# A graph layer and a mixture-of-experts layer in one kernel: the opening stage, the block ends of the graph stage and the projection stage are rewritten

## What was changed

- Opening stage: `x` comes in four parts of 4, 6, 8 and 8 tiles, tables and weights between them; the moments and roots of a part are taken inside the loop. The loop is unrolled, with two buffers each for the turned rows, squares, norms and turned results; the engines work with lags of up to two blocks where they were up to four. The normalized rows go to `H1` at once, and POOL no longer copies them.
- Graph stage, block ends: POOL adds the normalized rows to X1 in the opening stage. The shares are 3 operations where they were 5. The blend is done by DVE in six operations on 128 x 128, at five places of the next block; ACT and POOL have no part in it. The moments are taken in two portions, the first ahead of the last block's blend, and both roots from one variance.
- Projection stage: unrolled, two buffers; the norm moves from DVE to ACT; the turn of the first block can start after the last exp of the graph stage.
- The constant rows of `Qs` and `Ks` are filled by DMA where POOL filled them by memset; the stacks go in three parts (blocks 0-3, 4-7, 8-12) where there were two, and each part is waited for when it is first needed.

The diff, cut to its core:

```diff
...
@@ -161,19 +163,20 @@
         blank = sb("blank", [P, ROW], F16)
 
         stat = sb("stat", [P, 8, NT], F32)
-        bias = sb("bias", [P, 2], F32)
+        bias = sb("bias", [P, 3], F32)
         unused = sb("unused", [P, 20], F32)
         nb_ = sb("nb", [P, 2, C], F32)
         tb = sb("tb", [P, BT], F32)
         tmp = sb("tmp", [P, 4096], F32)
-        sq, qn = tmp[:, 0:512], tmp[:, 512:1024]
-        ra, rb, qr = tmp[:, 0:512], tmp[:, 512:1024], tmp[:, 1024:1536]
+        sq = [tmp[:, 512 * k:512 * k + 512] for k in range(2)]
+        qn = [tmp[:, 1024 + 512 * k:1536 + 512 * k] for k in range(2)]
+        h_turned = [tmp[:, 2048 + BT * k:2048 + BT * k + BT] for k in range(2)]
+        nb_ffn = [tmp[:, BT * k:BT * k + BT].rearrange("p (t c) -> p t c", t=2) for k in range(2)]
+        tb_ffn = [tmp[:, 512 + BT * k:512 + BT * k + BT] for k in range(2)]
+        ra, rb, qr = ([tmp[:, at + 512 * k:at + 512 * k + 512] for k in range(2)] for at in (1024, 2048, 3072))
         Eg = [tmp[:, 1024 + 512 * k:1536 + 512 * k] for k in range(2)]
         Em = [tmp[:, 2048 + 512 * k:2560 + 512 * k] for k in range(3)]
         g_halves = U[:, :, :].rearrange("p t c -> p (t c)").bitcast(F16)
-        u_flat = U[:, :, :].rearrange("p t c -> p (t c)")
-        g_scaled = u_flat[:, 2048:2560].rearrange("p (t a c) -> p t a c", t=2, a=2)
-        g_own = u_flat[:, 2560:2816].rearrange("p (t c) -> p t c", t=2)
         Gh = [g_halves[:, 1024 * k:1024 * k + 512] for k in range(GRING)]
         Gl = [g_halves[:, 1024 * k + 512:1024 * k + 1024] for k in range(GRING)]
         H16 = Qs[:, :, :, :].rearrange("p b h t -> p (b h t)")[:, 0:NT * HW16].rearrange("p (t c) -> p t c", t=NT)
...
@@ -385,12 +404,17 @@
 
         @block.sync
         def _(sp):
-            for k, (t0, t1) in enumerate(X_PARTS):
+            def load_x(k):
+                t0, t1 = X_PARTS[k]
                 sp.dma_start(X1[:, t0:t1, :], x[:, t0:t1, :]).then_inc(x_in[k], 16)
+            load_x(0)
             sp.dma_start(tab[:, :], tables).then_inc(tab_in, 16)
+            load_x(1)
             sp.dma_start(small[:, :], w_small).then_inc(small_in, 16)
-            sp.dma_start(tab16[:, :], tables16).then_inc(tab_in, 16)
-            sp.dma_start(places[:, :, :, 0], rows_at).then_inc(tab_in, 16)
+            load_x(2)
+            load_x(3)
+            sp.dma_start(tab16[:, :], tables16).then_inc(tab16_in, 16)
+            sp.dma_start(places[:, :, :, 0], rows_at).then_inc(tab16_in, 16)
             hj = NT // 2
 
             def load_adj(i, slot):
@@ -399,6 +423,13 @@
                     sp.dma_start(adj2[:, slot, k * hj:(k + 1) * hj, :],
                                  adj[i, :, k * hj:(k + 1) * hj, :]).then_inc(adj_in[k], 16)
             load_adj(0, 0)
+            sp.wait_ge(blank_ready, 1)
+            sp.dma_start(Ks[NH:32, :, :].rearrange("p g t -> p (g t)").rearrange("p (n c) -> p n c", c=2 * C),
+                         blank[NH:32, 0:2 * C].unsqueeze(1).to_broadcast([32 - NH, NKV * TP // (2 * C), 2 * C])
+                         ).then_inc(first_rows, 16)
+            sp.wait_ge(tab16_in, 32)
+            sp.dma_start(Ks[0:NH, :, :].rearrange("p g t -> p (g t)").rearrange("p (n c) -> p n c", c=C),
+                         ones16[0:NH, :].unsqueeze(1).to_broadcast([NH, NKV * TP // C, C])).then_inc(first_rows, 16)
             for k in range(2):
                 sp.wait_ge(adj_in[k], 16)
             load_adj(1, 1)
@@ -412,6 +443,10 @@
             sp.dma_start(rope_f, rope).then_inc(rope_in, 16)
 
 
+            sp.wait_ge(g_prop, NP)
+            sp.dma_start(Qs[0:32, :, :, :].rearrange("p b h t -> p (b h t)").rearrange("p (n c) -> p n c", c=2 * C),
+                         blank[0:32, 0:2 * C].unsqueeze(1).to_broadcast([32, NB * NH * BT // (2 * C), 2 * C])
+                         ).then_inc(first_rows, 16)
             for part, (b0, b1) in enumerate(STACKED):
                 sp.wait_ge(ql_done, b1)
                 sp.wait_ge(qh_done, b1)
@@ -469,61 +504,40 @@
             pool.memset(H16[:, :, C:C + 1], 1.0).then_inc(filled, 1)
             pool.memset(bias[:, 0:1], LN_EPS).then_inc(filled, 1)
             pool.memset(bias[:, 1:2], RMS_EPS).then_inc(filled, 1)
+            pool.memset(bias[:, 2:3], LN_EPS * RMS_EPS).then_inc(filled, 1)
             pool.memset(V[:, :, :, HD + 1:VM], 0.0).then_inc(filled, 1)
             pool.memset(V[:, :, :, HD:HD + 1], 1.0).then_inc(filled, 1)
 
-            def keep_h(i):
-
+            def split_h(i):
                 pool.wait_ge(norm_ready, i + 1)
-                pool.tensor_tensor(H1[:, bass.ts(i, 2), :], nb_[:, :, :],
-                                   ones.unsqueeze(1).to_broadcast([P, 2, C]), ALU.mult).then_inc(h_kept, 1)
-
-            def split_h(i):
-                pool.wait_ge(h_kept, i + 1)
-                pool.tensor_copy(H16[:, bass.ts(i, 2), 0:C], H1[:, bass.ts(i, 2), :]).then_inc(h_high, 1)
+                pool.tensor_copy(H16[:, 2 * i:2 * i + 2, 0:C], H1[:, 2 * i:2 * i + 2, :]).then_inc(h_high, 1)
                 pool.wait_ge(h_high, 2 * i + 1)
-                pool.tensor_tensor(H16[:, bass.ts(i, 2), C + 1:HW16], H1[:, bass.ts(i, 2), :],
-                                   H16[:, bass.ts(i, 2), 0:C], ALU.subtract).then_inc(h_high, 1)
+                pool.tensor_tensor(H16[:, 2 * i:2 * i + 2, C + 1:HW16], H1[:, 2 * i:2 * i + 2, :],
+                                   H16[:, 2 * i:2 * i + 2, 0:C], ALU.subtract).then_inc(h_high, 1)
+                pool.tensor_tensor(X1[:, 2 * i:2 * i + 2, :], X1[:, 2 * i:2 * i + 2, :], H1[:, 2 * i:2 * i + 2, :],
+                                   ALU.add).then_inc(x_kept, 1)
             pool.memset(blank[:, 0:2 * C], 0.0).then_inc(blank_ready, 1)
             pool.memset(blank[:, 2 * C:2 * C + 2].bitcast(I32), NOWHERE).then_inc(blank_ready, 1)
             pool.memset(blank[:, 2 * C + 2:ROW], 0.0).then_inc(blank_ready, 1)
-            pool.wait_ge(tab_in, 48)
             for i in range(NB):
-                keep_h(i)
                 split_h(i)
 
-            pool.memset(Ks[0:32, :, :], 0.0).then_inc(pool_step, 1)
-            pool.wait_ge(pool_step, 1)
-            pool.memset(Ks[0:NH, :, :], 1.0).then_inc(filled, 1)
-
-
-            def blend(i):
-                pool.wait_ge(shares_ready, i + 1)
-                pool.tensor_tensor(g_own, H1[:, 2 * i:2 * i + 2, :],
-                                   gs[:, 4:6].unsqueeze(2).to_broadcast([P, 2, C]), ALU.mult).then_inc(blend_step, 1)
-                pool.wait_ge(g_read, 2 * (i + 1))
-                for half in range(2):
-                    pool.wait_ge(blend_step, 3 * i + 1 + half)
-                    pool.tensor_tensor(g_own, g_own, g_scaled[:, :, half, :], ALU.add).then_inc(blend_step, 1)
-                pool.wait_ge(blend_step, 3 * i + 3)
-                pool.tensor_tensor(X1[:, 2 * i:2 * i + 2, :], X1[:, 2 * i:2 * i + 2, :], g_own,
-                                   ALU.add).then_inc(x1_done, 2)
-            for i in range(NB):
-                blend(i)
 
             def rope_add(i):
                 pool.wait_ge(rope_parts, i + 1)
-                wait(pool, qh_done, i)
-                pool.tensor_tensor(qr, ra, rb, ALU.add).then_inc(rope_sum, 1)
+                wait(pool, qh_done, i - 1)
+                pool.tensor_tensor(qr[i % 2], ra[i % 2], rb[i % 2], ALU.add).then_inc(rope_sum, 1)
 
             def q_low(i):
                 pool.wait_ge(qh_done, i + 1)
-                pool.tensor_tensor(QKl[:, :, bass.ts(i, BT)], qr.rearrange("p (a t) -> p a t", a=2),
-                                   QKh[:, :, bass.ts(i, BT)], ALU.subtract).then_inc(ql_done, 1)
-                pool.wait_ge(ql_done, i + 1)
-            skewed(pool, NB, [(1, q_low), (0, rope_add)])
-
-            pool.memset(Qs[0:32, :, :, :].rearrange("p b h t -> p (b h t)").bitcast(F32), 0.0).then_inc(filled, 1)
+                pool.tensor_tensor(QKl[:, :, i * BT:(i + 1) * BT], qr[i % 2].rearrange("p (a t) -> p a t", a=2),
+                                   QKh[:, :, i * BT:(i + 1) * BT], ALU.subtract).then_inc(ql_done, 1)
+            for i in range(NB + 1):
+                if i > 0:
+                    wait(pool, ql_done, i - 1)
+                    q_low(i - 1)
+                if i < NB:
+                    rope_add(i)
 
 
             def attention_out(b):
...
                 tables_loaded += 1
             load_table(ACT.Exp)
-            def result_scaled(i):
-                act.wait_ge(shares_ready, i + 1)
-                wait(act, x1_done, 2 * i)
-                for t in range(2):
-                    halves = ps[:, 4 + i % 2 * 2 + t, 0:2 * (C + 1)].rearrange("p (a c) -> p a c", a=2)[:, :, 0:C]
-                    act.activation(g_scaled[:, t, :, :], halves, ACT.Copy,
-                                   scale=gs[:, 2 + t:3 + t]).then_inc(g_read, 1)
-
             for m in range(NP):
                 g_exps(m)
                 if m > 0:
                     g_highs(m - 1)
```

(281 more changed lines are left out.)

67 lines of the change are left out of this document (43 added, 24 removed).

## What the kernel has to compute

```python
def gnn(f, adj, Wq, Wk):
    Qn = cos_normalize(f @ Wq.T); Kn = cos_normalize(f @ Wk.T)
    att = softmax(where(adj > 0, Kn @ Qn.T, -9e15), axis=1)
    prop = att @ f
    mask = (sum(adj, axis=1) > 0)[:, None]        # rows without a neighbour keep f
    prop = mask * prop + (1 - mask) * f
    return 0.5 * prop + 0.5 * f

def ffn(x):                                       # 4 heads of 32, 2 kv heads, causal, one sequence
    h = rmsnorm(x, ln1_w)
    q, k, v = rope(h @ wq.T), rope(h @ wk.T), h @ wv.T
    x = x + causal_attention(q, k, v) @ wo.T
    flat = rmsnorm(x, ln2_w)
    w = top2_of_8(softmax(flat @ router_w.T))     # mixture of 8 experts
    return x + sum(w[:, e] * (silu(flat @ w1[e].T) * (flat @ w3[e].T)) @ w2[e].T for e in range(8))

x = x + gnn(layernorm(x), adj, Wq, Wk)
x = x + ffn(layernorm(x))
```

## Where the time went without the edit

| | |
|---|---|
| time, median of 3 runs | 1054.78 us (1052.43 to 1055.07) |
| the profiled execution's own time | 1057.5 us |
| its span | 1055.7 us |
| busy: PE, DVE, ACT, POOL | 81%, 70%, 51%, 37% |
| share of the chain that ended last: PE, DVE, issue, POOL | 54%, 16%, 15%, 8% |
| opening stage, first matmul of the graph stage | 92.2 us |
| graph stage, last of its matmuls to the first turn of the projection stage | about 343 to 352.4 us |
| projection stage, last POOL step | 407.0 us |
| first exp of the attention | 420.4 us |
| expert weights W2 in use | 540.5 us |

### Its profile

How to read it: one execution, slowest core, us unless ns; L and a number is a source line. 1 busy time by engine, 2 the same in 40 slices (tenths; PEclk the granted TensorE clock), 3 DMA queues, 4 the chain that set the end, 5 groups by cost and what they waited for, 6 DMA issues and landing times.

```text
span 1055.7 us, 19037 instructions
## 1 busy us (share of the span) xinstructions
PE 856.5 (81%) x6268; PEld 526.8 (50%) x6268; DVE 734.0 (70%) x1469; ACT 540.8 (51%) x836; POOL 385.4 (37%) x422
## 2 busy tenths in 40 slices
PE   3546998999998583788979889999999995399991
PEld 2335887887877462333423433334343221288880
DVE  4566999999999792755647777777766221377773
ACT  1325887887887232145535434454455664266650
POOL 4360112112121365025432562544423434157672
PEclk9866999999999896898989999999999997599996
DMA  8100363453543014999930000100000000112215
GB/s 338 51 0 1 139 245 138 176 215 130 218 173 131 0 45 102 215 152 149 149 79 1 1 1 11 36 16 1 15 17 0 21 1 11 50 53 76 75 60 195
DMA packets 54504, 92.01 MB, mean 87 GB/s; under 512 B 4218, under 2 KB 46078, under 8 KB 50576
## 3 DMA queue, kind: packets, MB, share of 16 engines
q1 hardware_dynamic: 50640, 83.99, 30.0%
q0 software_dynamic: 3776, 6.88, 1.9%
HBM read 63.67 MB, written 24.27 MB: 83 GB/s over the span
## 4 chain that ended last, share of the span: by engine, by line
PE 54%; DVE 16%; issue 15%; POOL 8%; DMA 3%; ACT 3%; POOLq 0%; DVEq 0%; SPq 0%; ACTq 0%
PE ps L1436 12%; PE ps L1579 7%; PE ps L1415 7%; PE ps L1320 6%; PE ps L1383 5%; PE ps L1333 4%; DVE cm L1008 4%; DVE U L922 3%; PE ps L1591 3%; PE ps L1298 2%; PE ps L1335 2%; DMA half_bytes<-in_w 2%; POOL tmp L517 1%; POOL adj_bytes L548 1%; POOL U L540 1%
## 5 line engine op out<-in xcount | busy, mean ns | idle before, releaser
L1008 DVE TENSOR_REDUCE cm<-ps 128x2 f32<-128x512 f32 (+1 forms) x364 | 224.6, 667 | 113.9 <-PE ps L1383 112.7
L752 ACT ACTIVATE tmp<-ps 128x1024 f32<-128x1024 f32 (+1 forms) x182 | 180.1, 992 | 225.8 <-PE ps L1415 178.0
L1436 PE MATMUL ps<-tmp,V 128*64 128x512 f32 (+1 forms) x728 | 198.5, 624 | 17.7 <-ACT tmp L752 13.6
L1333 PE MATMUL ps<-Qs,U 128*128 128x257 f16 x676 | 131.7, 275 | 17.6 <-DVE U L922 17.4
L1320 PE MATMUL ps<-half_bytes 128*128 128x256 f16 x1014 | 140.5, 276 | 1.4 <-DVE half_bytes L906 1.4
L922 DVE TENSOR_TENSOR U<-tmp,U 128x512 f16<-128x512 f32 x169 | 133.0, 787 | 0.0
L915 DVE SCALAR_TENSOR_TENSOR tmp<-adj_bytes,tmp 128x512 f32<-128x512 int32 x169 | 122.2, 723 | 4.3 <-ACT tmp L688 2.9
L1335 PE MATMUL ps<-Qs,U 128*128 128x129 f16 x676 | 122.4, 221 | 0.0
L1383 PE MATMUL ps<-Ks,Qs 128*128 128x256 f16 (+1 forms) x728 | 112.2, 276 | 7.9 <-DVE cm L1008 7.7
L688 ACT ACTIVATE tmp<-ps 128x512 f32<-128x512 f32 x169 | 100.7, 596 | 33.0 <-PE ps L1320 33.0
L1415 PE MATMUL ps<-Qs,Ks 128*128 128x512 f16 (+1 forms) x364 | 114.9, 389 | 1.2 <-DVEq L1030 1.2
(11 more groups left out here) (163 smaller groups left out, 1182.5 us busy)
## 6 DMA issues: line engine op xcount, KB each, us to landing
adj_bytes<-in_adj SPq DMA_DIRECT2D x26, 1664.0 KB, 10.1
slot_rows<-blank SPq DMA_DIRECT2D x6, 2405.0 KB, 42.7
half_bytes<-in_w SPq DMA_DIRECT2D x3, 1536.0 KB, 9.7
Qs<-slot_rows SPq DMA_DIRECT2D x33, 130.0 KB, 2.2
adj_bytes<-in_rope SPq DMA_DIRECT2D x1, 3328.0 KB, 10.8
Qs<-half_bytes SPq DMA_DIRECT2D x12, 144.0 KB, 2.7
slot_outs<-Qs POOLq DMA_INDIRECT x66, 2.6
X<-in_x SPq DMA_DIRECT2D x2, 448.0 KB, 4.6
```

Of the source, the lines that this page charges most:

```text
L752: act.activation(dst, pair, ACT.Exp, scale=SCALE).then_inc(e_ready, 1)
L1008: dve.tensor_reduce(cm[:, t, 2 * g:2 * g + 2, j:j + 1].rearrange("p h j -> p (h j)"), row_bank(a_seen)[:, 0:2 * keys].rearrange("p (h k) - ...
L1333: pe.matmul(bank[:, 0:HW16], Gh[m % GRING][:, at:at + P], H16[:, 2 * j + w, :], start=(j == 0 and w == 0), stop=False, skip_group_check=True)
L1436: ins = pe.matmul(dst, V[:, 2 * j + u, g, :], src, start=k == 0, stop=k == slots(i) - 1, skip_group_check=True)
```

## Forecast, written ahead of the run

DVE was taken to limit the graph stage, single buffers the opening, and POOL and ACT in turn the projection loop. Gains of 22 + 14 + 7.5 + 3.5 + 1.5 = 48.5 us gave 1006 us, range 992 to 1022.

## Timing with the edit

Run time went down by 5.4%.

The changed kernel takes 997.39 us (994.61 to 1000.32, 4 runs) against 1054.47 us before; the ratio is 0.9462, with a 95% interval of 0.9431 to 0.9494. The spans of the profiled executions are 995.4 and 1055.7 us.

The account below looks back on a forecast made before the run.

Parts of the forecast that it names:

- Opening stage: Second buffers and shorter lags give 17 us, earlier start and shorter tail 13, moments inside the loop cost 8: 22 gained.
- Graph stage: Blending on DVE removes POOL's slowing of mask and split, adds some 1.3 us: about 1.1 us a block, 14 gained.
- the stacks: Loading of the stacks: faster stacks give 1.5 us.
- the fall of the clock: Denser opening: the clock falls; with a costly blend, about 1060 us; chance of a slower kernel 0.02.
- the 3 us a block: Graph stage: blend on DVE costs more than POOL's slowing; with a falling clock, about 1060 us; slower 0.02.
- Gap ahead of the projections: End of the graph stage: PE stands 9.09 us before the first turn; moments taken early should save 7.5.
- Projection loop: POOL's sum, ACT's high half, POOL's low half stay in turn; a block goes from 3.65 to 3.4 us, 3.5 gained.
- The lead of the attention: After the projections, attention starts some 10 us sooner, counted as nothing: it would only wait longer for W2.

## Afterwards

### Why the prediction held, and where its terms were off

The outcome was a gain of 57 us (1054.47 to 997.39), where 48.5 us were forecast, for 1006 us in a range of 992 to 1022. In the spans of the profiled executions the gain is 60.3 us: 28.4 in the opening stage, 22.5 up to the first rotary sum, 6.0 in the projection loop, 2.1 in the stacks, 1.6 at the end, less 0.3 between. The main cause is that neighbours held engines up: in the opening stage and the projection loop engines waited for each other, and in the graph stage, where DVE was busy for 244.85 of 251 us, POOL's work stretched DVE's. Three parts of this were shown alone: the order of two steps and the memset in the opening stage (7.8 and 6.3 us of it), and POOL's work beside DVE in the graph stage (put back, it cost 25 us).

**Opening stage: the gain was right in kind, its reason wrong, its size short (22 us forecast, 28.4 measured).** The prediction held that single buffers made a block 5.1 us long. With the turned rows, squares, sums, roots, norms and turned results in one buffer again and the new order kept, a block stayed at 3.26 us, the stage ended 0.56 us later, and the kernel showed no measurable difference (ratio to the kernel before 0.9466, against 0.9462). What the second buffers would do in the old order was not run. What made a block long was in part ACT's order: the root of a block stood behind the high half of the one ahead, which waits for PE's turn, and DVE waited 1.6 to 2.7 us for it. With those two steps exchanged and nothing else, the kernel before took 0.9878 of its time, a block fell from 5.06 to 4.28 us (mean distance of the first ten roots), and the opening stage ended 7.8 us sooner.

A second cause was not seen at all: POOL's memset of the rows of Ks held an operation of DVE of 0.17 us for 5.21 us, and a second memset held the next such operation for 0.69. With those rows filled by DMA alone, the kernel before took 0.9922 of its time, and the stage ended 6.3 us sooner. The Trainium skill, SBUF — State Buffer, section Who interferes with whom, says that DVE and POOL share a pair of ports, that DVE in a two-port mode and POOL exclude each other on it for a whole instruction, and that the one that issues second is blocked. The trace of the kernel before agrees: the held operation began 0.45 us after a memset of 5.63 us and ended with it. A reciprocal and a product that reads PSUM, beside the second memset, kept their usual 0.18 and 0.69 us. In the kernel with the exchanged steps the order of the records does not agree: the operation is recorded 0.17 us ahead of the memset and was held for 5.83 us all the same.

The first normalized rows come 5.3 us earlier in the changed kernel (12.97 to 7.70 us). These three make 19.4 us of 28.4, if they add up; the other 9.0, from the order on DVE and PE, the shorter lags, the unrolled loop and the normalized rows that pass through no buffer of their own, less the moments taken inside, were not isolated. One more thing changed with them: the granted clock rose from 0.72 (16 to 92 us) to 0.89 (16 to 64 us). Before, from 37 us on, blocks whose four projection matmuls took 2.06 us were 5.6 us long, and those with 1.2 us 4.6; in the changed kernel those matmuls took 1.03 us in most of the later blocks. PE's pace may thus have had a share in the 5.1 us; no run here isolates it. And the fall of the clock that the prediction named as a danger did not come.

Term by term the forecast was further off than its sum. From the first root to the last one the loop gave 21.6 us (65.57 to 43.94), the moments included, where 17 less 8, so 9, were forecast; the start up to the first root gave 5.6 and the end behind the last one 1.1, so 6.7, where 13 were. The two misses have opposite signs, and that the sum came as near as it did is luck.

**Graph stage: held (14 us forecast, 12 blocks of 1.30 us, 15.6, measured).** The prediction held that DVE is the limit and that POOL's blend stretches its operations. A block went from 19.16 to 17.86 us. With four products put on POOL in each of 12 blocks, for which nobody waits, a block took 19.94 us, a split beside them 1.22 us where it takes 0.68, and the kernel rose from 0.9462 to 0.9733 of the time before. So POOL's work alone can cost 2.08 us a block, more than the whole gain; that the number of linked operations had no part in the gain was not shown. The working of the forecast does not close: 2 us of slowing less 1.3 for the blends is 0.7 us a block, and it wrote 1.1. By the starts of DVE's operations the slowing was 2.03 us in the block from 124.60 us on and the six blends cost 1.58; the share operations, to which the forecast gave no value, fell from 0.85 to 0.24 us. That makes 1.06, near the 1.1 by a term that it didn't name; the remaining 0.24 us of the measured 1.30 were not traced. The blends cost well under the 3 us a block that the prediction feared.

**Gap ahead of the projections: near (7.5 us forecast).** The prediction held that moments taken early would shorten PE's stand ahead of the first turn. PE's idle time went from 9.09 to 2.99 us, 6.1 less; from the end of the graph stage's matmuls to POOL's first sum it went from 16.0 to 9.5 us, 6.5 less.

**Projection loop: right limit, too small (3.5 us forecast, 6.0 measured).** The prediction held that POOL's sum, ACT's high half and POOL's low half go on in turn, and they do. A block went from 3.65 us to 3.19, where 3.4 was expected: POOL no longer waits for its own low half ahead of the next sum, which before cost 0.22 us, and its wait for ACT's high half fell from 1.03 us in most blocks to 0.81. The stacks gave 2.1 us, where 1.5 were forecast.

**The lead of the attention: the boldest step held.** The prediction gave no value to the earlier start of the attention, since W2 arrives behind the blank fill and the fill hangs on the end of the stacks. The first exp came 67.0 us sooner than before, but the first use of W2 58.7, and ACT's wait for W2 grew from 9.98 to 15.38 us. With the constant rows of Qs filled by POOL again, the first exp came at 365.29 us and the kernel took 1005.8 us; with them filled by DMA, on the same chip, the first exp came at 354.11 us and the kernel took 1005.73 us (in a form whose opening stage costs 0.56 us more), and ACT waited 15.87 and 24.26 us. With the load of W2 put ahead of the last two fills, the kernel took 981.29 us on that chip, 24.4 us less, as much as the whole wait of 24.26.

### What to carry to other kernels

Before giving a loop more buffers, look at what each engine's queue puts ahead of the step that the next engine waits for: one step that waits for a third engine delays all behind it, and exchanging two steps may do what buffers don't. An operation that suddenly takes several times its usual length names a neighbour; look at what POOL does at that time, even if nobody waits for it. And follow a stage's lead to the next wait for a transfer: if that transfer hangs on something else, the lead is worth nothing until the transfer is moved.

### What the runs showed of the hardware

- POOL's memset of 4 rows by 6656 float16 took 5.63 us, as long as that of 32 rows and as that of 32 rows of float32.
- A memset held DVE's float32 TENSOR_SCALAR on 128 x 4 for 5.21 us, its whole remaining length; the reciprocal next to it took 0.18 us beside the second memset. With two steps of ACT exchanged the operation was held for 5.83 us, though its record starts 0.17 us ahead of the memset's.
- Beside POOL's products of 128 x 256 a split of DVE, which reads two tiles of SBUF, took 1.22 us where it takes 0.68, and two blends 1.61 where they take 0.61.
- During the same blank fill the DMA engines moved 150 GB/s on one chip and 137 on another (window 380 to 450 us of the changed kernel and of that with one buffer). W2 waits for the fill, and ACT's wait for it was 15.38 us on the first and 24.26 on the second.
- The clock: in the 7 us in which PE did nothing while ACT waited for W2, the granted clock was 0.50, the lower of its two levels (1.2 GHz); over the 10 us after it, 0.74; with the wait gone it stayed at 1.00 (2.4 GHz) throughout.
